# One Transformer block with routed experts: the router's choice made between weight preparations, and four shared FFN groups on each side of the expert blocks

**Profile.** One profiled execution on the slowest core, in us unless ns is written; L12 is line 12 of the kernel. 1 busy time (PEld: TensorE's weight loads), 2 busy tenths in 40 slices (PEclk: granted clock), 3 DMA queues, 4 the chain that ended last, 5 costly groups with the idle time before them and its releaser, 6 DMA issues. The chain is left out here.

```text
span 1181.4 us, 27436 instructions
## 1 busy us (share of the span) xinstructions
PE 1087.7 (92%) x8498; PEld 962.2 (81%) x8499; DVE 827.3 (70%) x1718; ACT 681.4 (58%) x2324; POOL 685.6 (58%) x881
## 2 busy tenths in 40 slices
PE   4799999999999999999999999669999799999982
PEld 3688888888888888888888888558778799998872
DVE  5878878878878887887887887447544366654564
ACT  5667766776775776776677677232333255554220
POOL 4577777776777777777778677220676000001775
PEclk9899999999999999999999999779999899999996
DMA  8011211111121121121111111082676444443385
GB/s 298 23 44 46 73 48 46 60 59 46 50 69 46 41 78 41 46 76 43 46 59 60 46 41 43 27 269 73 208 226 224 155 130 126 140 125 107 113 269 171
DMA packets 104160, 114.77 MB, mean 97 GB/s; under 512 B 10153, under 2 KB 91442, under 8 KB 103730
## 3 DMA queue, kind: packets, MB, share of 16 engines
q1 hardware_dynamic: 89074, 86.84, 23.3%
q0 software_dynamic: 6144, 16.79, 4.2%
q10 hardware_dynamic: 8896, 10.55, 2.9%
HBM read 63.29 MB, written 50.86 MB: 97 GB/s over the span
## 5 line engine op out<-in xcount | busy, mean ns | idle before, releaser
L399 ACT ACTIVATE sq_junk<-qk 128x128 bf16<-128x128 f32 x640 | 188.5, 298 | 57.2 <-DVE qk L541 57.0
L1180 POOL DMA_INDIRECT ex_all<-sorted_y,slot x64 | 67.0, 1047 | 186.8 <-DMA sorted_y<-raw_p 167.6
L343 POOL TENSOR_TENSOR rnorm<-meansq,neg_half 128x4 f32<-128x4 f32 x160 | 161.7, 1011 | 12.5
L62 PE MATMUL yb<-wo_h,ot_h 128*128 128x256 f32 x512 | 155.1, 303 | 12.4 <-DVE ot_l L648 12.4
L528 DVE TENSOR_TENSOR qt_l<-turn,qt_h 128x512 f16<-128x512 f32 x128 | 85.6, 689 | 89.8 <-ACT qt_h L489 89.8
L64 PE MATMUL yb<-wo_h,ot_l 128*128 128x256 f32 x512 | 144.6, 282 | 0.0
L63 PE MATMUL yb<-wo_l,ot_h 128*128 128x256 f32 x512 | 144.1, 282 | 0.0
L348 POOL TENSOR_TENSOR qk<-qk,rnorm 128x512 f32<-128x512 f32 x128 | 133.4, 1042 | 10.1
L325 POOL TENSOR_TENSOR probs<-probs,row_max 128x512 f32<-128x512 f32 x64 | 69.0, 1078 | 98.6 <-DVE row_max L565 98.6
L399 ACT ACTIVATION_READ_ACCUMULATOR sq_junk<-qk 128x1 f32 x640 | 121.1, 189 | 0.0
L541 DVE TENSOR_TENSOR qk<-work,bias 128x512 f32<-128x512 f32 x160 | 105.9, 679 | 17.7 <-PE work L64 17.7
(11 more groups left out here) (214 smaller groups left out, 3494.4 us busy)
## 6 DMA issues: line engine op xcount, KB each, us to landing
sorted_x<-zeros SPq DMA_DIRECT2D x32, 288.0 KB, 2.7
raw_p<-sorted_x SPq DMA_DIRECT2D x36, 256.0 KB, 2.7
sorted_y<-raw_p SPq DMA_DIRECT2D x36, 256.0 KB, 2.2
xt<-in_x_dram SPq DMA_DIRECT2D x32, 128.0 KB, 2.1
ct<-in_ctx_dram SPq DMA_DIRECT2D x32, 128.0 KB, 2.2
xr<-in_x_dram SPq DMA_DIRECT2D x32, 128.0 KB, 2.0
x_scratch<-x SPq DMA_DIRECT2D x32, 128.0 KB, 1.7
x_scratch<-xn SPq DMA_DIRECT2D x32, 128.0 KB, 1.8
```

Of the source, the lines that this page charges most:

```text
L62: eng.matmul(out, stat_hi, mov_hi, start=first, stop=False)
L343: pool.tensor_tensor(rnorm[:, s], meansq[:, s], neg_half[:, s], ALU.pow).then_inc(rn_ready, 1)
L399: ins_ = act.activation(sq_junk[:, col:col + HD], qk[:, col:col + HD], ACT.Square, scale=1.0 / QK_GAIN, accum_out=sumsq[:, 4 * j + h:4 * j ...
L1180: pool.indirect_dma_start(picked[:, t, s, :], None, sorted_y, bass.IndirectOffsetOnAxis(ap=slot[:, s, t:t + 1], axis=0)).then_inc(y_in[n], 16)
```

**Old kernel.**

| What | Value |
|---|---|
| Device time, median of 3 runs | 1182.36 us (1180.46 to 1183.92) |
| Profiled execution, own time | 1183.13 us |
| Profiled execution, span | 1181.4 us |
| TensorE matmul busy | 1087.7 us, 92% of the span |
| VectorE busy | 827.3 us, 70% |
| ScalarE busy | 681.4 us, 58% |
| GpSimd busy | 685.6 us, 58% |
| Mean granted TensorE clock | 0.972 of full speed |

**Computes.**

```python
router = xf @ gate_w.T                                  # 8 experts
probs = softmax(router, axis=1)
top_p, top_i = top_k(probs, 2)
combine = zeros((n, E)).at[arange(n)[:, None], top_i].set(top_p)
h = silu(xf @ expert_fc1[e].T) * (xf @ expert_fc2[e].T) # F_MOE = 176, for each expert e
y = einsum('ne,enc->nc', combine, h @ expert_proj[e].T)
shared = silu(xf @ shared_fc1.T) * (xf @ shared_fc2.T) @ shared_proj.T   # F_SHARED = 704
y = y + sigmoid(xf @ shared_gate_w.T) * shared
x = x + tanh(g_ffn) * y
```

**Change tried.**

- The two best experts are found from the logits instead of the probabilities, in five pieces between the first five weight preparations, and their hits are counted after the first chunk of group 0. The slots are then worked out in group 0 instead of group 1. The weights of the two experts (`gains`) are made from the exponentials at the end of group 0.
- Four groups run ahead of the expert blocks and four behind, instead of five and three.
- The gathers alternate between a group that comes behind the blocks and one that came ahead of them. For a group behind the blocks the gathered rows are added to the tokens first, in chunk 3, and the shared part last; the rows of the earlier groups are added in chunk 0 of the next groups and in chunk 4 of the last one.
- Four buffers instead of two hold the tokens behind the blocks (two lie in the memory of raw weights), and the last group is stored in four pieces, each as soon as its 128 tokens are done.

```diff
@@ -861,9 +861,10 @@
     HALF = P // 2
     FULL = SH_CHUNKS - 1
     assert SH_TAIL == HALF and FB <= HALF
-    BEFORE = NG - 3
+    BEFORE = NG - 4
     PAIRS = NB // 2
     LAG = 6
+    BELOW_ALL = 1e30
     PE_PAIRS = 6
 
     with ExitStack() as es:
...
@@ -912,6 +913,8 @@
 
         xg_h, xg_l = sb("xg_h", [P, 2, KC, GROUP], F32R), sb("xg_l", [P, 2, KC, GROUP], F32R)
         xy = sb("xy", [P, 2, GT, C])
+        xy_of = [xy[:, 0, :, :], xy[:, 1, :, :]]
+        xy_of += [raw_fc[:, 2 * i:2 * i + 2, :, :].rearrange("p r f c -> p (r f) c") for i in range(2)]
         act_s = sb("act_s", [P, 2, GROUP])
         hid = sb("hid", [P, 2, GROUP])
         hid_h, hid_l = sb("hid_h", [P, 2, GROUP], F32R), sb("hid_l", [P, 2, GROUP], F32R)
...
@@ -970,13 +973,19 @@
         beside = {(2 + m // 2 // SH_CHUNKS, m // 2 % SH_CHUNKS): (m, m + 1) for m in range(0, len(ex_prep), 2)}
 
 
-        join_at = {(NG - 2, 1): NG - 3, (NG - 2, 2): 0, (NG - 2, 4): 1,
-                   (NG - 1, 1): NG - 2, (NG - 1, 2): 2, (NG - 1, 4): 3, (NG - 1, 5): 4}
-        order = [join_at[at] for at in sorted(join_at)] + [NG - 1]
-
-        jobs = [(n, x1_dram, part_dram) for n in range(BEFORE)]
-        jobs += [(n, x1_dram if n >= BEFORE else part_dram, out_tok) for n in order]
+        gather_order = [n for pair in zip(range(BEFORE, NG), range(BEFORE)) for n in pair]
+        join_at = {(n, 3): n for n in range(BEFORE, NG)}
+        join_at.update({(n, 0): n - BEFORE - 1 for n in range(BEFORE + 1, NG)})
+        join_at[NG - 1, 4] = BEFORE - 1
+        order = gather_order[:-2] + [BEFORE - 1, NG - 1]
+
+        jobs = [(n, x1_dram, part_dram, n % 2) for n in range(BEFORE)]
+        jobs += [(n, x1_dram if n >= BEFORE else part_dram, out_tok, i % 4) for i, n in enumerate(order)]
         job_of = {n: BEFORE + i for i, n in enumerate(order)}
+
+        def uses_before(j):
+
+            return sum(jobs[i][3] == jobs[j][3] for i in range(j))
 
         def rows_of(c):
 
@@ -1046,22 +1055,33 @@
                                 ).then_inc(xg_in[n % 2], 16)
 
         def load_job(queue, j):
-            n, src, _ = jobs[j]
-            if j >= 2:
-                queue.wait_ge(xy_out[j % 2], j // 2 * 16)
+            n, src, _, buf = jobs[j]
+            if uses_before(j):
+                queue.wait_ge(xy_out[buf], uses_before(j) * 16)
             if src is part_dram:
-                queue.wait_ge(xy_out[n % 2], (n // 2 + 1) * 16)
-            queue.dma_start(xy[:, j % 2, :, :], src[n * GROUP:(n + 1) * GROUP, :].rearrange(
-                "(j p) c -> p j c", p=P)).then_inc(xy_in[j % 2], 16)
+                queue.wait_ge(xy_out[n % 2], (uses_before(n) + 1) * 16)
+            queue.dma_start(xy_of[buf], src[n * GROUP:(n + 1) * GROUP, :].rearrange("(j p) c -> p j c", p=P)
+                            ).then_inc(xy_in[buf], 16)
+
+        def loaded(queue, j):
+            queue.wait_ge(xy_in[jobs[j][3]], (uses_before(j) + 1) * 16)
 
         def store_job(queue, j):
-            n, _, dst = jobs[j]
-            if j < BEFORE:
-                queue.wait_ge(sh_taken, (j + 1) * GT)
+            n, src, dst, buf = jobs[j]
+            if src is part_dram:
+                queue.wait_ge(finished, n + 1)
             else:
-                queue.wait_ge(finished, j - BEFORE + 1)
-            queue.dma_start(dst[n * GROUP:(n + 1) * GROUP, :].rearrange("(j p) c -> p j c", p=P),
-                            xy[:, j % 2, :, :]).then_inc(xy_out[j % 2], 16)
+                queue.wait_ge(sh_taken, (n + 1) * GT)
+            queue.dma_start(dst[n * GROUP:(n + 1) * GROUP, :].rearrange("(j p) c -> p j c", p=P), xy_of[buf]
+                            ).then_inc(xy_out[buf], 16)
+
+        def store_last(queue):
+            j = len(jobs) - 1
+            n, _, dst, buf = jobs[j]
+            for i in range(GT):
+                queue.wait_ge(sh_taken, n * GT + i + 1)
+                t = n * GT + i
+                queue.dma_start(dst[t * P:(t + 1) * P, :], xy_of[buf][:, i, :]).then_inc(xy_out[buf], 16)
 
         def load_fc(queue, c):
             if c >= RAW:
@@ -1134,15 +1154,19 @@
                     step(k, q, k * 2 + q)
             for m in range(PAIRS - 2, PAIRS + 3):
                 step(m // 2, m % 2, m)
-            load_job(sp, BEFORE + 1)
-            for j in range(BEFORE, len(jobs)):
+            last = len(jobs) - 1
+            for j in range(BEFORE + 1, BEFORE + 4):
+                load_job(sp, j)
+            for j in range(BEFORE, last):
+                n = jobs[j][0]
+                if BEFORE <= n < NG - 2:
+                    load_tokens(sp, n + 2)
                 store_job(sp, j)
-                if j + 2 < len(jobs):
-                    load_job(sp, j + 2)
-                if j == BEFORE:
-                    load_tokens(sp, NG - 1)
-            for i in range(2):
-                sp.wait_ge(xy_out[i], len(range(i, len(jobs), 2)) * 16)
+                if j + 4 <= last:
+                    load_job(sp, j + 4)
+            store_last(sp)
+            for buf in range(4):
+                sp.wait_ge(xy_out[buf], 16 * sum(GT if j == last else 1 for j in range(len(jobs)) if jobs[j][3] == buf))
 
         @block.gpsimd
         def _(pool):
@@ -1174,7 +1198,7 @@
             for i in range(2):
                 pool.wait_ge(b_out[i], PAIRS // 2 * 16)
             pool.wait_ge(b_done, PAIRS)
-            for n in order:
+            for n in gather_order:
                 for t in range(n * GT, (n + 1) * GT):
                     for s in range(2):
                         pool.indirect_dma_start(picked[:, t, s, :], None, sorted_y,
...
@@ -1285,14 +1309,47 @@
             wide = lambda t: t.unsqueeze(2).broadcast_to([P, T, NE])
             rank = kept["rank"][:, :].unsqueeze(1).broadcast_to([P, T, NE])
             expert_logits = logits[:, :, 0:NE]
-            link(dve.tensor_reduce(col["max"][:, :], expert_logits, AX.X, ALU.max))
-            link(dve.tensor_tensor(prob[:, :, :], expert_logits, wide(col["max"][:, :]), ALU.subtract))
+            link(dve.tensor_reduce(col["top1"][:, :], expert_logits, AX.X, ALU.max))
+            link(dve.tensor_tensor(weight[:, :, :], expert_logits, wide(col["top1"][:, :]), ALU.subtract))
+
+            def find(values, top):
+
+                link(dve.tensor_tensor(hit[:, :, :], values, wide(top[:, :]), ALU.is_equal))
+                link(dve.tensor_tensor(hit[:, :, :], hit[:, :, :], rank, ALU.mult))
+
+            def choose(pick):
+
+                link(dve.tensor_reduce(col["place"][:, :], hit[:, :, :], AX.X, ALU.max))
+                link(dve.tensor_tensor(pick[:, :, :], hit[:, :, :], wide(col["place"][:, :]), ALU.is_equal))
+
+            def without_first():
+                link(dve.scalar_tensor_tensor(left[:, :, :], pick1[:, :, :], -BELOW_ALL, expert_logits,
+                                              ALU.mult, ALU.add))
+                link(dve.tensor_reduce(col["top2"][:, :], left[:, :, :], AX.X, ALU.max))
+
+            def both_hits():
+                dve.tensor_tensor(hit[:, :, :], pick1[:, :, :], pick2[:, :, :], ALU.add).then_inc(hits_ready, 1)
+
+            def picks(n):
+                if n == 0:
+                    dve.wait_ge(zeroed, n_zeroed)
+                    find(expert_logits, col["top1"])
+                elif n == 1:
+                    choose(pick1)
+                elif n == 2:
+                    without_first()
+                elif n == 3:
+                    find(left[:, :, :], col["top2"])
+                elif n == 4:
+                    choose(pick2)
+                    both_hits()
 
             for n in range(len(prep)):
                 dve.wait_ge(prep_high, n + 1)
                 for (src, low), (_, high) in zip(prep_views(n, 1), prep_views(n, 0)):
                     ins_ = dve.tensor_tensor(low, src, high, ALU.subtract)
                 ins_.then_inc(prep_low, 1)
+                picks(n)
 
 
             def shared_gates():
@@ -1300,36 +1357,15 @@
                 link(dve.tensor_scalar(col["sinv"][:, :], col["sig"][:, :], 1.0, None, ALU.add))
                 link(dve.reciprocal(col["sig"][:, :], col["sinv"][:, :]))
                 link(dve.tensor_scalar(sgate[:, :], col["sig"][:, :], tanh_g[:, 1:2], None, ALU.mult))
+
+            def gains():
                 dve.wait_ge(route_exp, 1)
-                link(dve.tensor_reduce(col["sum"][:, :], prob[:, :, :], AX.X, ALU.add))
-
-            def probabilities():
+                link(dve.tensor_reduce(col["sum"][:, :], weight[:, :, :], AX.X, ALU.add))
                 link(dve.reciprocal(col["inv"][:, :], col["sum"][:, :]))
-                link(dve.tensor_tensor(prob[:, :, :], prob[:, :, :], wide(col["inv"][:, :]), ALU.mult))
-                dve.wait_ge(zeroed, n_zeroed)
-
-            def find(values, top):
-
-                link(dve.tensor_reduce(top[:, :], values[:, :, :], AX.X, ALU.max))
```

(97 more changed lines are left out.)

**Forecast.** GpSimd's gathers bound the end before; TensorE with four groups would after. Last accumulators at 1158.7, plus 3 for additions, 1.66 for takings and 3.3 for the store give 1166.7; 1.0 above that, 1167.7 us, between 1159 and 1178.

**Effect.** Faster: a run takes 1.2% less time than it did.

The changed kernel takes 1167.05 us (median, 1166.39 to 1169.64); beside it the kernel before took 1181.98 us. The ratio is 0.9877, 95% interval [0.9856, 0.9898]: about 15 us faster. The profiled execution took 1167.33 us with a span of 1165.6 us, 15.8 us less than before.

The account below looks back on a forecast made before the run.

Parts of the forecast that it names:

- The front's cost: In weight preparation and group 0, ahead of the blocks: the added work, with gains made late, loses an estimated 4 us.
- Eleven small VectorE operations: In the weight preparation: about 0.46 us each, 5.1 us together, of which waits hide 1.7 us.
- the two waits counted: VectorE's waits in the weight preparation, expected to hide 1.7 us of the 5.1 us of added operations.
- Blocks and gathers: Expert blocks and the gathers behind them: both start 20 us earlier, and the last gather lands near 1154.7 us.
- The condition that the scatter be ready: Before the blocks: they start earlier only if the scatter is ready; it was said to start a group earlier too.
- TensorE was to set the end with four groups: Behind the blocks: TensorE, not the last gather, sets the end; group period 24.0 us, last group's first chunk at 1137.4.
- The additions: Behind the blocks: eight additions between chunks, 3.25 us of VectorE each, mostly beside TensorE; 3 us allowed in all.
- The first chunk at 1065.4: First chunk behind the blocks: moves from 1085.4 to 1065.4 us.
- the last accumulators at 1158.7: Last group: accumulators taken 21.3 us after its first chunk at 1137.4, at 1158.7 us, before the allowance for additions.
- takings and store: At the very end: four takings of 1.66 us together and 3.3 us for the store.
- The forecast span: Whole kernel: the span ends at 1166.7 us; the time stands 1.0 us above it.
- The way to be slower: Behind the blocks: addition waits for gathered rows, TensorE's clock falls for one group, 24 us more, about 1191 us; slower 0.06.

**Why the prediction was right.**

**The main cause.** Before, GpSimd's gathers set the end: the last of the 64 started at 1171.9 us and landed at 1174.7, and addition and store closed the span at 1181.4. With half of these gathers taken out, the kernel before fell from about 1183 to 1172.9 us; with half of them taken out of the changed kernel nothing moved (1167.4 against 1167.05 us). One group of the shared FFN went from ahead of the blocks to behind them, into TensorE's idle time there, and with it the gathers started 21.6 us earlier. With that group put back and nearly all else of the change kept (the gathered rows of three groups then had to be added at the end, and the last rows stored whole), the kernel took 1185.3 us, 18.3 us more than the changed kernel, and ended with a wait for gathered rows again. The gain does not come without the move of the group. Whether the move alone would bring all of it, with two token buffers and the old order of additions, was not run.

**The front's cost was estimated at 4 us.** The accumulators of group 0 come 4.4 us later, but at the last group ahead of the blocks, where the cost counts, 2.6 us are left; in the pair of traces with half of the gathers it is 4.3 us. So the size is about right, but the parts are not, and that they add up is partly luck. Eleven small VectorE operations in the weight preparation were to cost 5.1 us less 1.7 hidden in waits, 3.4 us, which leaves 0.6 for the expert weights made late in group 0. Measured, the first chunk of group 0 comes 2.0 us later: the preparation hid more than the two waits counted (a third one, of 0.89 us, stands between them). Inside group 0, 2.4 us are lost: TensorE's counting of the hits, now behind the first chunk, delays the second by 0.7 us, which the prediction left out, and with the expert weights the way from the last chunk to the accumulators is 1.5 us longer. What comes back in group 1, where the slots were worked out before, the prediction left out too.

**Blocks and gathers were to move by 20 us.** The last work of VectorE on the blocks moved by 20.4 us (from 1079.31 to 1058.89): a group of 24.0 us, less the 2.6 of the front, 0.6 by which the preparation began later, and 0.4 more by the blocks' end. The gathers moved by 21.6 us. The first chunk of TensorE's groups behind the blocks moved by 18.8 us only: 1.6 us went to TensorE, which began them at the lower clock (last section). The condition that the scatter be ready rested on the routing: with the choice of experts put back into group 0 and the slots into group 1, TensorE waited 15.3 us for the first blocks instead of 4.1, even in the fastest execution (1171.3 us), and the kernel took 1179.4 us (median). So the earlier routing costs 2.6 to 4.3 us by the time the blocks begin and is needed for the whole gain; the wait explains some 4 of the 12.3 us that the kernel then takes longer, and where the rest goes is open.

**TensorE was to set the end with four groups.** It does: the first chunks of the four groups stand 24.0, 24.0 and 24.1 us apart, as far as those of two groups before (24.0), and TensorE is busy for 23.20 us of each 24.00 us from 1068 to 1140 us. Every wait of VectorE behind the blocks ends with TensorE or ScalarE, none with a gather.

**The additions were allowed 3 us in all.** They cost 1.4 us, nearly all in the last group, which holds two of them in consecutive chunks: from its first chunk to its accumulators it takes 22.7 us instead of 21.3. In the first three groups they hide all but 0.1 us. The place of the additions matters at the end: with the own rows of a group added behind its shared part, and the last group stored whole, the kernel took 1172.9 us, 5.8 us more: 3.3 us for the addition that then stands last, 0.9 for the store and 1.4 for TensorE's lower clock.

**The sum.** The first chunk at 1065.4 was forecast and came at 1066.6; the last accumulators at 1158.7 plus 3 for the additions, and came at 1161.5; takings and store came to 4.1 us instead of 5.0, the store in four pieces ending 2.5 us behind the last taking. The forecast span of 1166.7 us stands against 1165.6 us. The time was put 1.0 us above the span; in the profiled execution it is 1.7 us above (1167.33 us). That 1167.7 us comes so near the measured 1167.05 us is partly luck: the terms are off by 0.7 to 1.6 us each, with both signs.

**The way to be slower did not come about.** An addition was to wait for gathered rows, and TensorE, held up by it, to run a whole group at the lower clock. No addition in the changed kernel waits for gathered rows. The margin is small at the end: the last gather is issued at 1149.2 us and lands 3.3 us later if it takes the median of the 64, about 1.6 us before the addition that needs it starts (1154.11 us); that margin is an estimate. The clock did fall to its lower level at the beginning of the groups, but for some 3.5 us of matmuls, not for a group, and cost 1.6 us.

The Trainium skill, GPSIMD Engine Reference, section "When to use GPSIMD", calls GpSimd the only option for gather and scatter with indices from data. If that holds, the gathers cannot be divided among engines, and an earlier start is a way to an earlier end. The traces agree with it so far as all 64 stand one behind the other on GpSimd in both kernels; no run here tried another engine.

**What to carry to other kernels.**

When a serial chain on another engine begins at the end of a stage and closes the program, move independent work of the main engine from ahead of that stage to behind it, until the two end together; taking half of the chain out, as here (1183 to 1172.9 us), tells beforehand whether it is the limit. Look at what must be ready for the earlier start (here the scatter, and so the routing), and pay for that even on the main path if the price, here 2.6 to 4.3 us, is below the gain. Then order the tail so that what comes last on the main engine is followed by as little as possible: late arrivals added first, the last store in pieces.

**What the hardware showed beyond that.**

TensorE's clock at the same place differs between the two kernels. Windows of 4 us from about the first matmul behind the blocks, first the kernel before, then the changed one (stretch: us, busy us and count of TensorE's matmuls and weight loads, VectorE, ScalarE and GpSimd, granted clock, DMA share, GB/s):

```profile
1082.40:1086.40 4.00, 4.00 (x18) 3.29 (x19) 0.69 (x1) 0.60 (x1) 0.00 (x0) 1.00 0.65 199
```

```profile
1061.90:1065.90 4.00, 3.88 (x10) 3.11 (x11) 0.00 (x0) 0.62 (x2) 0.85 (x1) 0.57 0.64 184
```

The granted clock is 1.00, the level of 2.4 GHz, before, and 0.57 in the changed kernel, mostly the level of 1.2 GHz. In the timeline of TensorE the first matmul shows it, in the kernel before and in the changed one:

```profile
1082.40 0.47 PE L62 MATMUL ps<-xg_h,w_h 128*128 128x512 f32 x1 [0.73 <-issue]
```

```profile
1062.02 0.62 PE L62 MATMUL ps<-xg_h,w_h 128*128 128x512 f32 x1 [0.73 <-ACT raw_p L1279]
```

It takes 0.62 us in the changed kernel and 0.47 us before, behind the same wait of 0.73 us and the same last blocks; VectorE waits 7.32 us for the group's first chunk instead of 5.70. The changed kernel with half of its gathers fell too (0.72 us for this matmul); all four other kernels traced, three of them variants of the changed one, took 0.47 us behind the same wait of 0.73 us. What made the clock fall in two and not in the others is open. The Trainium skill, TensorE: Matmul & The Clock Gate, section "What's actually happening", has the clock switch between these two levels with the engine's recent activity. The traces agree on the two levels, but the kernel before and the changed one, with the same work there (140.65 us of matmuls in 144 us before, 141.66 us in 147 us after, while the blocks run), came out on different sides.

With the gathered rows of each group behind the blocks added after its shared part, the last matmuls show the same: after TensorE had waited 2.09 us for VectorE, those of 128x256 went from 0.28 to 0.41 us, while behind the same wait of 2.09 us in the changed kernel they stayed at 0.28 us.
